# Narrow one-hot rows of a graph layer: three operations with a scalar per partition in place of one with two broadcast inputs

## The diff under test

The one operation that compared a broadcast row of column numbers (`iota`, f32) with three broadcast columns of low parts is replaced by three, one for each column of 128 edges. Each compares the first 128 elements of the 16-bit row `iota_s` with one f32 scalar per partition, and stands in front of the operation that makes `z` of the same column. The copy of the code for edges in further windows is not changed.

```diff
                 dve.wait_ge(a_block, after(t.n - RZ))
-                dve.tensor_tensor(low_hot[j][:, :, :], iota[:, :].unsqueeze(1).to_broadcast([P, KA, P]),
-                                  low_f[:, bass.ds(t.n * KA, KA)].unsqueeze(2).to_broadcast([P, KA, P]), ALU.is_equal)
                 for k in range(KA):
+                    dve.tensor_scalar(low_hot[j][:, k, :], iota_s[:, 0:P], low_f[:, bass.ds(t.n * KA + k, 1)], None, ALU.is_equal)
                     last = dve.tensor_scalar(z[j][:, k, :], iota_s[:, :], place[:, bass.ds(t.n * KA + k, 1)], None, ALU.is_equal)
                 last.then_inc(a_z, 1)
```

## The program it belongs to

```python
# L0: nodes = src, hedges = dst
xw = x @ W
m = segment_sum(xw[src], dst) * B_inv[:, None]        # B_inv: 1 / edges of each dst
out = segment_sum(m[dst], src) * D_inv[:, None] + b   # D_inv: 1 / edges of each src
x1 = layernorm(x + softmax(out, axis=1))
# L1: per edge
h = relu(concat([x1[src], edge_attr]) @ W1 + b1)
msg = relu(h @ W2 + b2)
out = x1 + segment_sum(msg, dst)
result = layernorm(x1 + relu(layernorm(out) * gamma + beta) @ Wu + bu)
```

## Where the time went without the edit

| what | before |
|---|---|
| median of the runs | 2848.02 us |
| profiled execution, and its span | 2843.77 us, 2842.0 us |
| VectorE busy, whole span | 1666.0 us (59%), 3849 instructions |
| GpSimd busy, whole span | 1612.6 us (57%) |
| TensorE busy, whole span | 2480.5 us (87%) |
| between 400 and 700 us (first stage): TensorE, VectorE, GpSimd busy | 262.60, 245.43, 229.91 us of 300 |
| granted TensorE clock in that stretch | 0.95 |
| between 100 and 1050 us: window sums on TensorE waiting for gathered rows | 31.3 us, 25 times |
| between 100 and 1050 us: VectorE's `acc` waiting for ScalarE's `block_sb` | 97.2 us, 153 times |

### Profiler output for the unedited kernel

The page is one execution under the profiler, slowest core; times in us unless marked ns, Lnnn a source line. Parts: engine busy times, 40 slices in busy tenths (PEclk is TensorE's granted clock), DMA queues, the critical chain, the costliest instruction groups (busy, mean ns, idle before and its releaser), DMA issues.

```text
span 2842.0 us, 77957 instructions
## 1 busy us (share of the span) xinstructions
PE 2480.5 (87%) x25748; PEld 1989.2 (70%) x25749; DVE 1666.0 (59%) x3849; ACT 1263.5 (44%) x1907; POOL 1612.6 (57%) x1840
## 2 busy tenths in 40 slices
PE   4898889888888869999999986889888988998977
PEld 4888888888888865555454544777777777877764
DVE  6888878788787863321212234566665655665643
ACT  4444444444444431113333355455554555555545
POOL 5777777777777763320000004777777777777730
PEclk9999999999999989999999986999999999999998
DMA  4555555555555555456565643444444444444411
GB/s 108 168 160 165 164 158 164 159 168 161 162 158 164 160 179 169 148 166 194 181 197 179 189 119 102 131 131 130 131 133 128 131 131 131 134 132 131 133 55 46
DMA packets 196702, 415.74 MB, mean 146 GB/s; under 512 B 50957, under 2 KB 89877, under 8 KB 196318
## 3 DMA queue, kind: packets, MB, share of 16 engines
q1 hardware_dynamic: 131630, 253.34, 29.0%
q0 software_dynamic: 62688, 154.18, 19.7%
q10 hardware_dynamic: 2000, 3.75, 0.4%
HBM read 290.25 MB, written 120.82 MB: 145 GB/s over the span
## 4 chain that ended last, share of the span: by engine, by line
PE 44%; POOL 23%; issue 16%; POOLq 4%; DVE 4%; DMA 3%; ACT 3%; DVEq 2%; SPq 0%; ACTq 0%
POOL rows L493 18%; PE ps L788 14%; PE ps L676 14%; PE ps L682 6%; POOL rows_a L467 5%; POOLq L290 3%; PE ps L883 2%; PE ps L861 2%; PE ps L872 2%; DMA rows_a<-in_x,src_i 1%; DMA rows<-p_d,src_i 1%; PE ps L811 1%; POOLq L481 1%; PE ps L891 1%; DVEq L290 1%
## 5 line engine op out<-in xcount | busy, mean ns | idle before, releaser
L493 POOL DMA_INDIRECT rows<-p_d,src_i x784 | 759.1, 968 | 724.8 <-DMA p_d<-p_sb 486.2
L467 POOL DMA_INDIRECT rows_a<-in_x,src_i x783 | 780.9, 997 | 259.0 <-issue 224.8
L676 PE MATMUL ps<-low_hot,z 128*128 128x128 bf16 x10179 | 676.5, 227 | 58.1 <-DVE acc L1054 31.7
L676 PEld LDWEIGHTS ps<-low_hot,z 128*128 128x128 bf16 x10179 | 615.2, 102 | 59.7 <-issue 30.4
L526 ACT ACTIVATE block_sb<-ps 128x1536 f16<-128x1536 f32 x261 | 378.7, 1451 | 489.5 <-PE ps L676 473.9
L788 PE MATMUL ps<-counts,m_parts 128*128 128x512 f16 (+3 forms) x2970 | 547.4, 342 | 0.0
L1027 DVE TENSOR_SCALAR z<-iota_s,place 128x1664 bf16<-128x1664 int16 x783 | 507.8, 702 | 0.0
L788 PEld LDWEIGHTS ps<-counts,m_parts 128*128 128x128 bf16 (+1 forms) x2970 | 271.0, 100 | 257.9 <-issue 8.8
L883 PE MATMUL ps<-W_sb,hid 128*128 128x128 f32 x3136 | 388.2, 278 | 0.0
L883 PEld LDWEIGHTS ps<-W_sb,hid 128*128 128x128 f32 x3136 | 372.5, 195 | 0.0
L1235 DVE TENSOR_TENSOR pre<-ps,rows 128x1024 f32<-128x1024 f32 x196 | 240.1, 1225 | 155.8 <-DMA rows<-p_d,src_i 90.0
(11 more groups left out here) (136 smaller groups left out, 2229.2 us busy)
## 6 DMA issues: line engine op xcount, KB each, us to landing
counts_d<-block_sb SPq DMA_DIRECT2D x1044, 104.0 KB
counts<-counts_d SPq DMA_DIRECT2D x195, 416.0 KB, 3.1
ea<-in_edge_t SPq DMA_DIRECT2D x196, 128.0 KB
counts<-counts_d SPq DMA_DIRECT2D x65, 320.0 KB, 3.0
rows<-p_d,src_i POOLq DMA_INDIRECT x784
rows_a<-in_x,src_i POOLq DMA_INDIRECT x783
p_d<-p_sb SPq DMA_DIRECT2D x49, 128.0 KB, 3.2
out_rows<-sm SPq DMA_DIRECT2D x7, 448.0 KB, 2.8
```

Of the source, the lines that this page charges most:

```text
L467: pool.indirect_dma_start(rows_a[n % RA][:, c % KA, :], None, x, bass.IndirectOffsetOnAxis(src_i[:, c:c + 1].bitcast(U32), 0))\
L493: pool.indirect_dma_start(rows[g % RING][:, c % K, :], None, p_d, bass.IndirectOffsetOnAxis(src_i[:, c:c + 1].bitcast(U32), 0))\
L676: last = pe.matmul(to, z_j[:, k, c * P:(c + 1) * P], low_j[:, k, :], start=(k == 0), stop=(k == KA - 1))
```

## A guess before measuring

The prediction took GpSimd's 783 gathers and their issue time (780.9 + 259.0 = 1040 us) to bound the first stage. Two opposing effects on gather length nearly cancel, 8 ns less each or 6 us, giving 2842 us, range 2820 to 2862.

## Measured

The kernel now needs 1.4% more time.

The kernel takes 2886.63 us after the change (median of four runs, 2885.47 to 2890.76) against 2849.11 us before (four runs). The ratio is 1.0138, with a 95% interval of 1.0115 to 1.016: slower by some 37.5 us. The range of 2820 to 2862 us did not hold it.

The account below looks back on a forecast made before the run.

Parts of the forecast that it names:

- GpSimd sets the pace of the first stage: First stage: 783 row gathers of 997 ns plus issue time fill 1040 us of GpSimd's time; the stage ends at about 1050 us.
- the change of VectorE's own work: VectorE, first stage: work changes by -0.39 to +0.22 us a group, mostly absorbed by waits of some 0.4 us and more.
- the forecast 0.16 to 0.78 us: VectorE, each group: estimated cost of the three new 128-element operations together, from 54 to 260 ns each.
- only the length of a gather could move the end: First-stage gathers: a changed mean gather length moves the end; 8 ns less a gather is 6 us over 783.
- The gather of 1.26 us: First-stage gather said to overlap the wide one-hot rows and the two-input operation, taking 1.26 us against 0.94 undisturbed.
- the two effects: On gathers: short new operations of the wide form disturb, the removed two-input operation no longer does; net 8 ns less each.
- the 43 us that the gathers lost: First stage before the change: mean gather 55 ns above the undisturbed one, 43 us over 783 gathers.
- The way to a slower kernel: First-stage gathers grow by 25 ns in the mean, 20 us, ending at 2868 us; slower by over 0.5% had chance 0.16.

## Looking back

### Why the prediction was wrong

The main cause of the slowdown: the short comparisons (128 columns, for the low parts) stand between the wide one-hot operations (`z`, 1664 columns) and put 0.725 us between their ends in place of 0.556, so that the wide operations no longer fall into step with GpSimd's gathers, and the gathers wait in place of VectorE. Before the change 331 of 783 wide operations waited, after it 15. A gather is held up by what VectorE executes 0.10 us after the gather's start, and the gathers that met a wide operation there lost 65.5 us in place of 18.1. The sum of all gathers rose from 780.9 to 819.4 us, and this 38.5 us is the 37.5 us of the result. With the change undone and only a memset of 240 elements between the wide operations (0.703 us apart), the kernel took 24.6 us more than before; with a memset of 96, which left them 0.573 us apart, 2.1 us more. So the distance alone is shown to cost about two thirds of the change's 38 us, at a slightly smaller distance than the change's.

- That GpSimd sets the pace of the first stage was right. It waited for next to nothing but its own issue in both traces, and the end of the stage moved by the change in gather time (its last gather starts 37.2 us later). TensorE was close behind it before the change: between 100 and 1050 us the chain that ended last ran through its matmuls of counts and window sums for 39% and 16%, and through the gathers for 15%; after the change the gathers have 69%.
- That the change of VectorE's own work would not show was right. The three short operations have 251 ns each in the records and take some 0.16 us each from start to start of the next operation, 0.49 us in all, within the forecast 0.16 to 0.78 us and close to the 0.47 us of the operation that they replace. VectorE waited longer for others after the change (`acc` 171.4 us, 97.2 before, in the rows a wait for ScalarE's `block_sb` and not for TensorE).
- That only the length of a gather could move the end was right, and so was its price: the mean gather times 783.
- The gather of 1.26 us that the prediction laid to the wide operations was misread. It starts at 605.57 us; 0.10 us later VectorE executes the old operation for the low parts (605.46 to 606.01), and the first wide one starts only at 605.93. The gather goes on at about 0.42 us, where the operation with two inputs ends.
- The step that failed is "I take the two effects to cancel but for some microseconds", by which a gather would take 8 ns less; it took 49 ns more. The two effects are what the removed operation no longer holds up and what the short ones hold up instead. Together they came out better than forecast: gathers that met the low parts of either form lost 17.4 us before and 0.1 us after. The sum put at nothing what the unchanged operations would do once they stood elsewhere: a delay of 0.17 us between wide operations changes which engine waits, and the wide ones cost the gathers 47.4 us more, `tile_hot` 10.2 us more.
- The rows that could have told it lay in the profile of before. There three wide operations in a row took 1.87 us in one group and 2.10 us in the next, with the same work: the difference is VectorE waiting. The mean of a wide operation, 702 ns, against 648 once it no longer waited, says how much: VectorE had been waiting some 42 us while gathers had their way, at no cost to the kernel, and the question was what would happen if it stopped. The estimate took only the 43 us that the gathers lost as what was at stake. The rows (start us, us):

```profile
599.37 1.87 DVE L1027 TENSOR_SCALAR z<-iota_s,place 128x1664 bf16<-128x1664 int16 x3
...
602.34 2.10 DVE L1027 TENSOR_SCALAR z<-iota_s,place 128x1664 bf16<-128x1664 int16 x3
```

- The way to a slower kernel that the prediction named (short operations of the wide kind disturb more gathers, 25 ns a gather, 20 us) had the right engine and sign, but not the mechanism, and half the size: the short operations held up 3 gathers, by 0.1 us in all.

The shared ports that the Trainium skill describes in "SBUF — State Buffer", section "Who interferes with whom", where whoever issues first has them for its whole instruction, go with what is seen only in part. A held gather goes on about where the wide operation ends. A waiting wide operation does not wait for the end of the gather: one that started 0.51 us into a gather took 0.85 us and ended at 1.36, so with its 0.64 us of undisturbed work it began at about 0.72 us, an estimate, and the gather ended at 0.94. The Trainium skill, "SBUF — State Buffer", section "Summary: rules for kernel authors", advises to schedule whichever operation is off the critical path. By the traces the change did the reverse of what this is for, as VectorE, with slack, stopped waiting and GpSimd, without slack, began to.

Open: with the three short operations in front of the wide ones and nothing between those, the kernel took 2866.88 us, still 22 us over the kernel before. So standing between the wide operations accounts for some 16 of the change's 38 us over that arrangement. The rest is not the time that gathers lose to the low parts (14.7 against 17.4 us before the change). It is lost to wide operations (30.9 us, 18.1 before) and `tile_hot` (12.8 us, 4.1 before), and 8.7 us of it in 19 groups whose first wide operation starts less than 0.1 us before a gather and gets ahead of it. Before the change the gather got ahead in all 23 such groups, and what decides this was not settled. The memset of 240 elements alone gives 24.6 us, so the two shares do not simply add. Nor are the short operations after the change wholly without a part: 222 gathers held by a wide operation with a short one right behind it were let go at its recorded end, and some 0.03 us before it where nothing stood behind, which by an estimate from these two numbers is 7 us at most.

### What to carry to other kernels

When two engines contend and only one of them sets the pace, read who waits at present, from the difference between the mean of an operation and its shortest form, before anything is put between the contending operations: an engine with slack that waits is free, and a change that ends its waiting hands the wait to the other. The distance between the contending operations matters as well as their sum: here two wide operations fitted into one gather period of 1.25 us as long as what stood between them took 17 ns, and no longer at 147 ns. Operations that are short in the sum are not harmless in such a place.

### What the runs showed of the hardware

- A gather issued by GpSimd (0.94 us) is held up at a place 0.10 us after its start: in the traces of the eight kernels VectorE executed nothing there during 1116 gathers, and none of them took more than 965 ns. A wide comparison that stands there holds it until about its end; but of 23 that had started less than 0.1 us before the gather, behind the operation with two inputs, none did before the change. Gathers are held too by operations with two inputs in SBUF: after the change `tile_hot` alone stood there in 69 gathers, and 61 of them were longer. An addition with one input in PSUM (`acc`) alone stood there in 105 gathers of the eight traces, and none was longer.
- A short comparison (128 columns, a scalar per partition) alone stood at the place in 42 gathers after the change, and none was longer; with the three of them in a row, in front of the wide ones, 43 of 57 were.
- A wide comparison that starts 490 to 699 ns into a gather right behind another waited in 255 cases of 255 before the change, and the waiting ones ended 0.11 us into the next gather. Of those that started 850 to 1145 ns in (68 before, 309 after) none took over 700 ns, and the next gather was longer in 68 and 307 cases. Both are counted from 944 ns before the gather's end.
- A memset of 96 f32 between two comparisons of 1664 elements adds 17 ns to their distance, one of 240 elements 147 ns; a comparison of 128 int16 elements, 169 ns (0.725 against 0.556 us from end to end). The comparison behind a memset of 96 shows 0.54 us in the records in place of 0.64.
